# Decayed attention in chunks: the scores as three fp32r passes over high and low parts of q and the keys

**Profiler page.** The page is one execution under the profiler, slowest core; times in us unless marked ns, Lnnn a source line. Parts: engine busy times, 40 slices in busy tenths (PEclk is TensorE's granted clock), DMA queues, the critical chain, the costliest instruction groups (busy, mean ns, idle before and its releaser), DMA issues. The chain is left out here.

```text
span 2058.1 us, 28538 instructions
## 1 busy us (share of the span) xinstructions
PE 1891.1 (92%) x8076; PEld 1413.2 (69%) x8076; DVE 1316.1 (64%) x2458; ACT 1082.7 (53%) x2134; POOL 1092.2 (53%) x850
## 2 busy tenths in 40 slices
PE   5899999999999999999668899999999999999995
PEld 4667777777777777776456677777777777777763
DVE  4557666666666666666655566666666666676665
ACT  4445655555555555545344555565555555555542
POOL 1246555555555555565512555556556555555554
PEclk9999999999999999999879999999999999999998
DMA  4211121201111111110342211112111211111103
GB/s 162 82 57 47 52 62 36 66 33 64 36 63 44 60 47 51 56 41 21 131 142 75 62 47 52 57 45 62 42 56 31 76 36 61 46 51 56 41 22 121
DMA packets 67786, 123.03 MB, mean 60 GB/s; under 512 B 8640, under 2 KB 9664, under 8 KB 67712
## 3 DMA queue, kind: packets, MB, share of 16 engines
q1 hardware_dynamic: 66144, 116.93, 17.9%
q0 software_dynamic: 1568, 5.24, 0.7%
HBM read 113.49 MB, written 8.65 MB: 59 GB/s over the span
## 5 line engine op out<-in xcount | busy, mean ns | idle before, releaser
L1337 POOL TENSOR_TENSOR yw<-yw,s 128x512 f32<-128x512 f32 x128 | 164.7, 1287 | 548.4 <-ACT yw L735 548.4
L735 ACT ACTIVATE dec<-dec,ahead 128x128 f32<-128x128 f32 x512 | 163.9, 391 | 230.2 <-POOL dec L1317 230.2
L1323 POOL TENSOR_TENSOR q<-tq,tr 128x512 f32<-128x512 f32 x128 | 220.6, 1724 | 85.3 <-DVE tr L1026 80.7
L436 PE MATMUL pQ<-xh,wh 128*128 128x512 f32 x512 | 250.4, 489 | 0.0
L735 ACT ACTIVATE yw<-pY 128x512 f32<-128x512 f32 x128 | 76.7, 600 | 307.7 <-PE pY L436 283.1
L992 DVE TENSOR_TENSOR wl<-raw,wh 128x512 fp32r<-128x512 f32 x168 | 118.4, 739 | 180.8 <-ACT wh L735 180.5
L436 PE MATMUL pO<-wh,yh 128*128 128x512 f32 x512 | 205.6, 401 | 11.9 <-POOL yl L1342 11.1
L1342 POOL TENSOR_TENSOR yl<-yw,yh 128x512 fp32r<-128x512 f32 x128 | 165.8, 1295 | 93.9 <-ACT yh L735 93.9
L436 PE MATMUL pG<-xh,wh 128*128 128x512 f32 x512 | 215.3, 420 | 0.0
L436 PE MATMUL pO<-wl,yh 128*128 128x512 f32 x512 | 204.2, 399 | 0.0
L436 PE MATMUL pO<-wh,yl 128*128 128x512 f32 x512 | 204.1, 399 | 0.0
(11 more groups left out here) (192 smaller groups left out, 4304.7 us busy)
## 6 DMA issues: line engine op xcount, KB each, us to landing
raw<-wstream SPq DMA_DIRECT2D x224, 256.0 KB, 2.8
gb<-decay_rows SPq DMA_DIRECT2D x128, 256.0 KB, 3.3
acc<-x SPq DMA_DIRECT2D x16, 256.0 KB, 7.4
q<-gate_layer SPq DMA_DIRECT2D x16, 256.0 KB, 4.2
s<-x SPq DMA_DIRECT2D x16, 256.0 KB, 4.4
out<-q POOLq DMA_DIRECT2D x16, 256.0 KB, 2.7
s<-lora_a SPq DMA_DIRECT2D x2, 1024.0 KB, 10.6
q<-lora_b SPq DMA_DIRECT2D x2, 1024.0 KB, 13.2
```

What stands on the lines that cost most here:

```text
L436: return nc.tensor.matmul(o, l, r, start=start, stop=stop)
L735: return nc.scalar.activation(o, i, func, **kw)
L1323: tt(q_v[:, par, h, :], tq[:, :], tr[:, :], ALU.add).then_inc(g_q, 1)
L1337: tt(heads(yw[:, :]), heads(yw[:, :]), chunk_of(s_v, s), ALU.mult).then_inc(g_t, 1)
```

**Starting point.**

| | before |
|---|---|
| median of 3 runs | 2063.05 us (2061.8 to 2065.94) |
| profiled execution, its own time | 2059.93 us |
| its span | 2058.1 us |
| TensorE busy | 1891.1 us, 92% |
| VectorE busy | 1316.1 us, 64% |
| ScalarE busy | 1082.7 us, 53% |
| GpSimd busy | 1092.2 us, 53% |
| fp32 score matmuls (256 records) | 131.0 us busy |
| mean granted TensorE clock | 0.982 of full |

**Task.**

```python
x = hidden_states                      # (2, 1024, 512)
xn = layernorm(x)
q, k, v = xn @ Wq.T, xn @ Wk.T, xn @ Wv.T   # 32 query heads, 8 key/value heads, D = 128
q, k = rope(q), rope(k)
dt = softplus(xn @ Win.T + dt_bias); G = cumsum(dt * -exp(A_log_bias))  # in chunks of 128
scores = einsum('bhnid,bhnjd->bhnij', qc, kc)
y_intra = einsum('bhnij,bhnjd->bhnid', scores * causal_decay(G), v * dt)
y = y_intra + (qc * exp(G)) @ state    # the state is carried from chunk to chunk
y = y / rms(y) * gnorm_w * silu(xn @ Wg.T)
out = x + (y @ Wo.T) * silu(lora_ffn(xn))
```

**Change tried.** The rope'd keys `kT` are kept in one buffer, from which the transposition for the state still reads. ScalarE copies them to `kTh` (fp32r), GpSimd subtracts to `kTl`; the same is done with the step's chunk of q, into `qh` and `ql`, which have one buffer each. The scores are three fp32r matmuls over these parts, accumulated in the bank pS.

```diff
-        kT = [sb(f"kT{i}", UNIT) for i in range(2)]
+        kT = sb("kT", UNIT)
+        kTh = [sb(f"kTh{i}", UNIT, F32R) for i in range(2)]
+        kTl = [sb(f"kTl{i}", UNIT, F32R) for i in range(2)]
+        qh = sb("qh", 512, F32R)
+        ql = sb("ql", 512, F32R)
...
             def scores(t, s, u):
                 if s % CU == 0:
-                    pe.wait_ge(g_k, after(u)); pe.wait_ge(g_q, after(t + CU - 1))
+                    pe.wait_ge(a_kth, after(u)); pe.wait_ge(g_ktl, after(u))
+                pe.wait_ge(a_qh, after(t)); pe.wait_ge(g_ql, after(t))
                 pe.wait_ge(v_sf, after(t - 1))
-                mm(heads(pS[:, :]), chunk(kT, s), chunk_of(q_v, s), True, True).then_inc(pe_s, 1)
+                mm3(pS[:, :], chunk(kTh, s), chunk(kTl, s), qh[:, :], ql[:, :], True, True).then_inc(pe_s, 1)
...
+            def keys_t_hi(u, usb, t):
+                act.wait_ge(g_k, after(u)); act.wait_ge(pe_s, after(t))
+                f(kTh[usb][:, :], kT[:, :], ACT.Copy).then_inc(a_kth, 1)
+
+            def q_hi(c, s):
+                if s % CU == 0:
+                    act.wait_ge(g_q, after(c + CU - 1))
+                act.wait_ge(pe_s, after(c - 1))
+                f(heads(qh[:, :]), chunk_of(q_v, s), ACT.Copy).then_inc(a_qh, 1)
...
                     if ahead and h == 2:
+                        keys_t_hi(un, usb, t - CU + 1)
                         keys(un, usb, K - 1 if s < CU else K + CU - 1)
...
                     if nxt:
                         next_decay(t + 1, s + 1, T, b, g)
+                    if nxt:
+                        q_hi(t + 1, (s + 1) % CH)
                     if ahead:
                         gate_sigmoid(t + CU)
...
-            def key_sum(u, usb):
-                pool.wait_ge(v_kr, after(u))
-                tt(kT[usb][:, :], kr[:, :], vT[:, :], ALU.add).then_inc(g_k, 1)
+            def key_sum(u):
+                pool.wait_ge(v_kr, after(u)); pool.wait_ge(pe_kt, after(u - 1)); pool.wait_ge(a_kth, after(u - 1))
+                pool.wait_ge(g_ktl, after(u - 1))
+                tt(kT[:, :], kr[:, :], vT[:, :], ALU.add).then_inc(g_k, 1)
+
+            def keys_t_lo(u, usb, t):
+                pool.wait_ge(a_kth, after(u)); pool.wait_ge(pe_s, after(t))
+                tt(kTl[usb][:, :], kT[:, :], kTh[usb][:, :].bitcast(F32), ALU.subtract).then_inc(g_ktl, 1)
+
+            def q_lo(c, s):
+                pool.wait_ge(a_qh, after(c)); pool.wait_ge(pe_s, after(c - 1))
+                tt(heads(ql[:, :]), chunk_of(q_v, s), heads(qh[:, :]).bitcast(F32), ALU.subtract
+                   ).then_inc(g_ql, 1)
...
                     if nxt:
                         mask(t + 1, s + 1, T)
                         q_decayed(t + 1, (s + 1) % CH)
+                        q_lo(t + 1, (s + 1) % CH)
+                    if look and s % CU == 2:
+                        keys_t_lo(U + s // CU + 1, usb, t - CU + 1)
```

More of the change, by code:

```diff
@@ L179, in build @@
         mix = eg[:, :].rearrange("p (t m) -> p t m", t=NT)
-        win32 = kT[1][:, 0:P]
+        win32 = kT[:, 0:P]
         bsh = gcb[RANK:2 * RANK, :]
@@ L216, in build @@
             sem("pe_" + n) for n in pe_names]
-        act_names = ("w_hi", "expg", "decay", "ysq", "ysq_hi", "vT", "v32", "kn", "ln_ss", "rms", "y_hi",
+        act_names = ("w_hi", "expg", "decay", "ysq", "ysq_hi", "vT", "v32", "kn", "kT_hi", "q_hi", "ln_ss", "rms", "y_hi",
                      "exp_gate", "ln_gate", "sigm")
-        (a_wh, a_eg, a_dec, a_y2, a_y2h, a_vT, a_v, a_kn, a_ln, a_r, a_yh, a_e, a_u, a_sg) = act_sems = [
+        (a_wh, a_eg, a_dec, a_y2, a_y2h, a_vT, a_v, a_kn, a_kth, a_qh, a_ln, a_r, a_yh, a_e, a_u, a_sg) = act_sems = [
             sem("act_" + n) for n in act_names]
@@ L224, in build @@
             sem("dve_" + n) for n in dve_names]
-        pool_names = ("mask", "qsum", "ksum", "q_decayed", "gated_rms", "y_lo", "silu")
-        (g_mask, g_q, g_k, g_qe, g_t, g_yl, g_silu) = pool_sems = [sem("pool_" + n) for n in pool_names]
+        pool_names = ("mask", "qsum", "ksum", "q_decayed", "gated_rms", "y_lo", "silu", "kT_lo", "q_lo")
+        (g_mask, g_q, g_k, g_qe, g_t, g_yl, g_silu, g_ktl, g_ql) = pool_sems = [sem("pool_" + n) for n in pool_names]
         ln_stat, ln_mv, ln_lnv, ln_rstd, ln_xn, ln_tr, ln_xh, ln_xl = [
@@ L488, in keys_transpose @@
                     cols = slice(i * C, (i + 1) * C)
-                    last = nc.tensor.transpose(pK[:, cols], kT[usb][:, cols], ident)
+                    last = nc.tensor.transpose(pK[:, cols], kT[:, cols], ident)
                 last.then_inc(pe_kt, 1)
@@ L975, in _ @@
                 decay(P0, 0)
+                keys_t_hi(b * UNITS, 0, P0 - 1)
+                q_hi(P0, 0)
                 gate_sigmoid(P0 + 3)
@@ L1373, in steps @@
                     if look and s % CU == 1:
-                        key_sum(U + s // CU + 1, usb)
+                        key_sum(U + s // CU + 1)
                     if nxt:
@@ L1413, in _ @@
                         q_decayed(P0, 0)
+                        keys_t_lo(b * UNITS, 0, P0 - 1)
+                        q_lo(P0, 0)
                     else:
@@ L1416, in _ @@
                     if h == 0:
-                        key_sum(b * UNITS, 0)
+                        key_sum(b * UNITS)
                         mask(P0, 0, P0)
```

**Estimate beforehand.** TensorE, busy 92% of the span, was taken to bound the steps. Saving -16, chain and scores' wait +25, opening and last steps +4 gave about 13 us, taken a little lower: likeliest 2073 us, range 2055 to 2095.

**Effect.** Slower: a run takes 2.2% more time than it did.

| | before | after |
|---|---|---|
| median of the runs beside each other | 2062.43 us (4 runs) | 2108.65 us (4 runs, 2106.27 to 2109.51) |
| ratio | | 1.0222, 95% interval 1.0203 to 1.024 |
| span of the profiled execution | 2058.1 us | 2104.6 us |
| TensorE busy | 1891.1 us | 1897.4 us |
| ScalarE busy | 1082.7 us | 1164.4 us |

A forecast was written before the change was run, and what follows sets the result against it.

The forecast's parts named there:

- The saving on TensorE: Scores in 96 of 128 steps, TensorE never idle: three fp32r passes save 0.17 us a step, 16 us in all.
- The longer chain in the waiting steps: 32 steps waiting for `yw`: q copy lengthens ScalarE's chain, scores wait for `ql`; 0.6 to 1.0 us each, 19 to 32.
- That the copies fit in the other six steps of a group: Steps where TensorE hardly waits: ScalarE's and GpSimd's new copies and subtractions fit, barely, at no added time.
- The opening and the last steps of a batch: Opening of each batch and its last, short steps: together perhaps 2 to 6 us more.
- The strongest way to the other side: Fourth steps' wait has unseen slack, ScalarE copies while idle, 16 us saving stays nearly whole: 2049 us; faster 0.17.

The follow-up runs named there:

- the passes alone: Kernel before, with three fp32r passes for the scores, but high and low parts made once a batch, without per-step copies: 2057.61 us against 2058.24, ratio 0.9994.

**Why the prediction was wrong.**

The forecast was 2073 us with a range of 2055 to 2095; the kernel took 2108.65 us. The direction was right, and the loss of 46 us is over four times the forecast one.

A group of eight steps is told below by its time from its first pY product to the first one of the next group: 113.4 us before and 116.2 as changed. Step 0 runs from the group's first pY product to its second, step 1 from there to the third, and so on to step 7. Compared are the twelve of the 16 groups that are neither first nor last in a batch.

**The main cause** is the place of ScalarE's copy of q. It stands between the decay exponentials and the sigmoid, in a loop that runs through the mask (GpSimd), the exponentials, sigmoid, weight copies and rms (ScalarE), the product with the gate (GpSimd), `yw` (VectorE) and TensorE's pY product. With that one copy moved into a gap of ScalarE, and all the work of the change kept, the kernel took 2063.58 us beside 2059.74 us before (ratio 1.0021), against a ratio of 1.0222 as changed: about 41 us. The 4 us left are all that the other new work costs, the copies of the keys too, net of what the passes save. Three effects hang on the place, and the move shrinks all three at once:

- The chain is longer by 0.52 us in three of a group's eight steps. With the copies made and not read, a group took 115.0 us instead of 113.4 wherever the clock stayed up.
- The scores wait for `ql`, which is made after the copy. With TensorE kept busy in that wait a group took 114.7 us. The passes alone gave 112.7, and adding the 1.6 us of the copies to this gives 114.3; so by this estimate the wait itself adds some 0.4 us. It stands largely in place of the old wait for `yw`: with the copy moved, the scores still waited 2.14 us there, and a group took only 112.8 us.
- Behind the 2.86 us wait TensorE's clock stands at 1.2 GHz. Ten passes of filling work in the wait took 17 us off the whole kernel, and a group fell from 116.2 to 114.7 us. The longer chain can do this without the wait of the scores: with the copies made and not read the clock fell behind a 2.35 us wait for `yw` in six of the twelve groups.

So a group's 2.8 us are -0.7 for the passes, +1.6 for the chain, +0.4 for the wait and +1.5 for the clock.

**The saving on TensorE, 16 us: failed.** The prediction took 0.87 us for the fp32 scores and 0.70 for three passes, and let 0.17 us count in the 96 steps in which TensorE hardly waits. The price was right: with the passes alone the six steps in which TensorE hardly waits became 0.15 to 0.20 us shorter each, 1.06 us a group. The step that failed is from "not idle here" to "sets the time here". Step 1 of a group, one of the two waiting ones, grew by 0.37 us, since step 0 and step 1 together are set by the chain of the other engines: from VectorE's `yw` ahead of them to the one at their end took 30.51 us before and 30.52 us with the passes alone. So a group gained 0.7 us and not 1.0, and TensorE's waits for `yw` and `sl` grew by 13 us over the span. Of this smaller gain, some 11 us over 16 groups, almost nothing reached the end: with the passes alone the kernel took 2057.61 us beside 2058.24 (ratio 0.9994). In its profiled execution, with a span 3.1 us shorter than before, the clock fell in three groups in which it had stayed up before, 1.6 us each, and the first pY product came 1.9 us later. The traces of the eight kernels have that product anywhere from 125.4 to 130.2 us, so no cause is shown for the latter.

**The longer chain in the waiting steps, 19 to 32 us with the scores' wait: a right mechanism, one step a group too few.** 0.6 us was near the measured 0.52 us, and the scores' start was forecast well: `ql` 3.1 us after the old start of the scores, against a wait of 2.86 us. Chain and wait came to 2.0 us a group, some 32 us over 16 groups, where 25 stood in the sum. But step 0 of a group does not show as a wait at pY that it has no slack. Its longer chain comes out one step later, as a longer wait of TensorE for VectorE's `sl`, ahead of the pZ product (from 0.93 to 1.7 us in step 1 of a group).

**That the copies fit in the other six steps of a group: failed** for that step 0, with 0.52 us.

**The clock: missing, and one of the two largest errors.** The prediction let the scores stand still for 3 us and then went on at 0.23 us a pass. The changed kernel took about 0.43 us for each of eight passes behind that wait, 1.56 us a time. With the clock kept up by filling work the kernel was 17 us faster: 17 of the 36 us by which the forecast fell short, beside the 15 of 16 us of saving that did not come.

**The opening and the last steps of a batch, 2 to 6 us: too small.** The last group of each batch, where TensorE projects nothing in its second half, went from 86.2 and 87.6 us to 92.4 us, from its first pZ product to its last, 11 us for both; step 1 of these groups, with the wait and the clock in it, is 3.8 us of this in each.

**The strongest way to the other side**, that ScalarE would copy in idle time and the passes' 16 us stay, failed in both halves: the copy had gaps to go into, as its move showed, but did not stand in one, and the passes alone gave 0.6 us and not 16.

What stays open: what in these waits drops the clock. Of the twelve groups, it fell behind the waits of step 1 in none before (waits of 0.95 us for `sl` and 1.8 us), in one with the passes alone (1.3 and 2.0 us), in two with the copy moved (1.33 and 2.14 us), in six with the copies not read (1.5 and 2.35 us) and in ten as changed (1.7 and 2.86 us). Nothing was run to separate the two waits. Nor was the changed kernel run with `ql` made sooner and VectorE left alone.

**What to carry to other kernels.**

A split into high and low parts costs the engines that make them, and that these are half idle says nothing of the place: look for the gap in the timeline in which the engine waits for the engine you want to relieve, and put the copy there; this was worth 41 us of 2109 here. Look at what stands beside the gap too: GpSimd's subtraction, put into GpSimd's idle time, slowed VectorE, and the kernel took 27 us more. An engine that never waits in a step need not be what sets that step; before counting a saving there, look whether the step's other engines form a closed loop with it. And after a new wait on TensorE price the work behind it as well, at the lower clock.

**What the runs showed of the hardware.**

- TensorE's granted clock fell from 1.00 to between 0.53 and 0.58 after a wait of 2.86 us that followed one of about 1.7 us, and passes of 512 columns went from 0.23 to 0.43 us each. In five kernels in which these two waits went from 0.95 and 1.8 us up to these, it fell there in 0, 1, 2, 6 and 10 of twelve groups. Matmuls whose result was thrown away, put into the wait, kept it up and made the kernel 17 us faster.
- An fp32 matmul of 128x512 held TensorE for 0.87 us, three fp32r passes of the same size for 0.70 us: 0.17 us is what this exchange gives for each matmul.
- VectorE and GpSimd slowed each other: two operations of VectorE with two inputs in SBUF took 1.42 us where GpSimd stood idle, 2.45 us beside one GpSimd sum, and 3.58 us beside a sum and a subtraction; that subtraction took 1.74 us instead of 1.3. The operations that read PSUM (`tq`, `tr`) stayed at 0.68 us. The Trainium skill, "SBUF — State Buffer", section "Who interferes with whom", says: "A DVE instruction with two SBUF inputs contends with a GpSimd instruction that reads SBUF". The trace agrees, with 1.13 us for the pair.
